# A graph-network layer on one core: GpSimd weighs the second chunk of fifteen last pairs instead of eleven, and TensorE turns the last softmax group's weights two steps further up

## The chip, the cores and the metric

The kernel runs on one core of one Trainium2 chip. The metric is the device time of one execution, in microseconds (us). Before the change it is 2135.72 us, the median of three runs (2134.32 to 2140.13). All times "at" some number are counted from the start of the span of the profiled execution.

## The reference, cut to what matters

One layer of a graph transformer over 6,250 nodes of 256 features, with 100,000 edges sorted by target node, followed by a linear-attention mix and a routed feed-forward network:

```python
xn = layernorm(x)
x  = x + gnn(xn, edges) + mix(xn)        # the change lies in gnn's edge part
x  = x + ffn(layernorm(x))               # on the better half of the nodes

# the edge part of gnn, four heads of 64:
score = sum(q_att[etype, col] * k[row], -1) * pri[etype] / 8
ex    = exp(score - segment_max(score, col)[col])
alpha = ex / segment_sum(ex, col)[col]
agg   = segment_sum(alpha[..., None] * v_msg[etype, row], col)   # per target node
```

## The kernel before, in words

The edge part takes the edges in chunks of 256 edges; a chunk lies in two halves of 128 edges, one edge to a partition. There are 440 chunks, handled as NPAIR = 220 pairs of two. Every engine has a program of its own with a loop over the steps p of the pairs, and each engine runs its program strictly in the order in which it is written; semaphores tie the programs together.

What is done to a pair, and by whom:

- GpSimd (`pool_program`, L2468 to L2478) issues four indirect DMAs per pair (L2477) that gather keys and values into a ring of 21 blocks. Behind the gathers of all 220 pairs, in the same program, stands its loop of `weigh` (L2480 to L2490).
- TensorE `expand(p)` (L983) copies the target nodes' queries to the edges. VectorE multiplies them with the keys (`product`, L2017) and sums each head (`score`, L2027).
- Eight pairs make a softmax group; there are SG = 28, the last of four pairs (216 to 219). For a group TensorE turns the scores (`turn_scores`), VectorE scans for the running maximum (`row_tops` L2035 and L2037, `chain_rows` L2045 to L2058, `shift_rows` L2063 to L2067), ScalarE takes the exponential (`group_weights`, L1372), TensorE turns it back (`turn_weights`, L1026), and ScalarE copies the weights beside the values in the ring (`put_weights`, L1380).
- The values are weighed, that is, multiplied per edge and head by their weight, eleven steps after a pair's scores. ScalarE does it in 8 activations of 64 columns per chunk (`weigh`, L1393). For pairs from SHARED on it weighs the first chunk only, and GpSimd weighs the second with one 128x512 multiplication per pair (L2487). SHARED is 209 before, so GpSimd weighs for pairs 209 to 219.
- Thirteen steps after the scores TensorE sums the edges of each target (`scatter`, L999: 4 float32 calls, which the profile shows as 8 matmuls), with a one-hot matrix that VectorE builds (`edge_targets`, L2074). Fourteen steps after, VectorE adds the sums to the accumulator (`add_chunk`, L2103). Two PSUM banks serve the sums, so a scatter waits until the add of two chunks before has emptied its bank. `scale_sums` (L2091) rescales at each group's start; `load_places` (L2079) reads addresses every fourth step.
- Between these, each program takes pieces of the mix (`next(work)`): VectorE's inverse square root (L1983, and L1516 to L1528, nine small operations in one chain) and the last addition (L1992, L1995) are the ones met below.

The last group is placed by hand. ScalarE takes its exponential in step LAST_EXP = 224 and puts its weights in step LAST_PUT = 227; TensorE turns them in step LAST_TURN = 225, which comes behind that step's `scatter` (of pair 212):

```python
if p >= SUM_LAG:
    scatter(p - SUM_LAG)          # SUM_LAG = 13
...
if p == LAST_TURN:
    turn_weights(SG - 1)          # waits for ScalarE's exponential
```

GpSimd's `weigh(p)` waits for the pair's gathers and for the weights of the pair's group:

```python
G.wait_ge(rows_in.sem(p), rows_in.done(p))
G.wait_ge(ex_put, 2 * p // GC + 1)      # pairs 200-207: 26, 208-215: 27, 216-219: 28
```

Of the kernel before, what the change touches and what calls it, by code (L numbers as in the profile page):

```python
# [36 lines left out]
SG = -(-NCH // GC)  # L37
NPAIR = -(-NCH // 2)
PG = GC // 2
ROWS = GC * HALF  # L40
SLOTS = ROWS + 2
WEIGH_LAG, TARGET_LAG, SUM_LAG, ADD_LAG = PG + 3, PG + 4, PG + 5, PG + 6
# [51 lines left out]

ROUNDS = {0: ((12, 16), (8, 16), (4, 16), (0, 16)), 1: ((12, 16), (8, 16), (4, 16), (0, 16)), 2: ((8, 32), (4, 16), (0, 16))}
RADIX = 32
SHARED = NPAIR - WEIGH_LAG
LAST_EXP, LAST_TURN, LAST_PUT = NPAIR + 4, NPAIR + 5, (SG - 1) * PG + WEIGH_LAG
PAD_ROWS = N * R // (3 * P) - 1
INV_PARTS = 4  # L100

# [149 lines left out]
def build(nc, x, src, dst, etype, ntype, kW, qW, vW, aW, att, msg, pri, skip, mWq, mWk, mWv, mWm,  # L251
# [409 lines left out]
    def tensor_program():  # L661
# [325 lines left out]
        def scatter(p):  # L987
            TE.wait_ge(targets_made, p + 1)
            for c in (2 * p, 2 * p + 1):
                if p < SHARED:  # L990
                    TE.wait_ge(weighed, c + 1)
                elif c % 2 == 0:
                    TE.wait_ge(weighed, 2 * SHARED + p - SHARED + 1)
                else:
                    TE.wait_ge(weighed_too, p - SHARED + 1)
                b, k = psum.take(SB, "sum", c)
# [200 lines left out]
    def scalar_program():  # L1197
# [189 lines left out]
        def weigh(c):  # L1387
            A.wait_ge(ex_put, c // GC + 1)
            for j in range(HALF):
                rows = values_of(c, j)  # L1390
                for h in range(H):
                    seg = rows[:, h * DK:(h + 1) * DK]
                    ins = A.activation(seg, seg, ACT.Copy, scale=rows[:, C + h:C + h + 1])  # L1393
            ins.then_inc(weighed, 1)
# [11 lines left out]
        for p in range(NPAIR + SUM_LAG):  # L1406
# [12 lines left out]
            next(work, None)  # L1419
            if WEIGH_LAG <= p < SHARED + WEIGH_LAG:  # L1420
                weigh(2 * (p - WEIGH_LAG) + 1)
# [987 lines left out]
    def pool_program():  # L2409
# [71 lines left out]
        def weigh(p):  # L2481

            G.wait_ge(rows_in.sem(p), rows_in.done(p))
            G.wait_ge(ex_put, 2 * p // GC + 1)
            pair = ring[:, HALF:2 * HALF, block_of(p) + 1, :]
            rows = pair[:, :, 0:C].rearrange("p l (h d) -> p l h d", h=H)
            G.tensor_tensor(out=rows, in0=rows, in1=pair[:, :, C:AW].unsqueeze(3).to_broadcast([P, HALF, H, DK]), op=ALU.mult).then_inc(weighed_too, 1)  # L2487

        for p in range(SHARED, NPAIR):
            weigh(p)  # L2490
# [329 lines left out]
```

## Time and profile before

| what | value |
|---|---|
| time, median of three runs | 2135.72 us (2134.32 to 2140.13) |
| the profiled execution's own time | 2138.12 us |
| its span, first to last instruction | 2136.9 us |
| TensorE matmuls busy | 1894.5 us (89%) |
| VectorE busy | 1655.1 us (77%) |
| ScalarE busy | 1460.7 us (68%) |
| GpSimd busy | 1198.8 us (56%) |
| mean granted TensorE clock | 0.962 |

The pair loops run from about 548 us to 1776 us; the steps that the change touches are those from step 216 on, after about 1711 us. A busy share over the whole span says little on these last steps, so the rows below are taken from them alone. A row of the timeline gives start, duration, engine, line, operation, output from input, the count of merged instructions and, in brackets, the idle time before it with its releaser. The granted clock 1.00 is TensorE's full 2.4 GHz, 0.50 is 1.2 GHz.

### The profile page before, as it was taken

The numbers are of one execution on the slowest core, as the hardware profiler recorded it, in microseconds if no ns is written. First come the engines' busy times: TensorE is split into PE (matmuls) and PEld (weight loads), VectorE is DVE, ScalarE is ACT, GpSimd is POOL, SyncE is SP. The second block draws the span as 40 slices with busy tenths as digits, with TensorE's granted clock in tenths as the row PEclk, the third lists the DMA queues.
The fourth block names the chain that finished last, engine by engine and source line by source line (L and its number), as shares of the span: only waits on it lengthen the run. The fifth ranks groups of instructions, "written<-read, shape, count | busy, mean of one in ns | idle before, by whom it ended". The sixth has DMA issues, their size and how long they took to land.

```text
span 2136.9 us, 37589 instructions
## 1 busy us (share of the span) xinstructions
PE 1894.5 (89%) x10412; PEld 1437.7 (67%) x10412; DVE 1655.1 (77%) x4094; ACT 1460.7 (68%) x4926; POOL 1198.8 (56%) x1218
## 2 busy tenths in 40 slices
PE   6999998998789999999999998999999973947999
PEld 5865555554577887777778777777777752635666
DVE  8857776655489999989999998998999975876511
ACT  7855555555368888888888887888888873733321
POOL 0033333432777777767777776776777741602565
PEclk9999999999799999999999999999999986967999
DMA  7958789899899999999999999999999926671321
GB/s 236 316 190 324 314 324 299 339 360 385 290 329 304 307 326 310 311 299 305 314 302 317 322 324 298 299 313 286 314 318 317 318 75 198 183 258 48 123 83 51
DMA packets 271463, 583.73 MB, mean 273 GB/s; under 512 B 45078, under 2 KB 185962, under 8 KB 264600
## 3 DMA queue, kind: packets, MB, share of 16 engines
q0 software_dynamic: 93936, 384.51, 51.8%
q1 hardware_dynamic: 177320, 196.82, 28.3%
q8 instruction: 87, 1.43, 0.3%
q14 instruction: 120, 0.98, 0.1%
HBM read 407.81 MB, written 176.99 MB: 274 GB/s over the span
## 4 chain that ended last, share of the span: by engine, by line
PE 61%; DVE 16%; issue 7%; ACT 5%; DMA 4%; POOL 4%; DVEq 2%; SPq 0%; POOLq 0%; ACTq 0%
PE bank L999 11%; PE bank L983 8%; PE bank L818 7%; PE bank L1191 4%; PE bank L797 4%; PE bank L1178 4%; PE bank L879 4%; POOL arena L2477 3%; PE bank L964 3%; ACT arena L1393 3%; PE bank L664 3%; DMA arena<-table,arena 2%; PE bank L1143 2%; PE bank L708 2%; PE bank L720 2%
## 5 line engine op out<-in xcount | busy, mean ns | idle before, releaser
L2477 POOL DMA_INDIRECT arena<-table,arena x880 | 866.1, 984 | 327.0 <-issue 252.0
L1393 ACT ACTIVATE arena<-arena 128x64 f32<-128x64 f32 x3432 | 839.7, 340 | 0.0
L999 PE MATMUL bank<-arena 128*128 128x260 f32 x1760 | 436.8, 391 | 42.7 <-DVE arena L2103 39.7
L999 PEld LDWEIGHTS bank<-arena 128*128 128x128 f32 x1760 | 322.5, 191 | 115.8 <-issue 69.7
L2017 DVE TENSOR_TENSOR arena<-bank,arena 128x512 f32<-128x512 f32 x440 | 300.8, 686 | 88.6 <-PE bank L983 58.0
L983 PE MATMUL bank<-arena 128*128 128x256 bf16 x2640 | 336.7, 276 | 6.9 <-DVE arena L2017 6.9
L983 PEld LDWEIGHTS bank<-arena 128*128 128x128 bf16 x2640 | 259.0, 99 | 63.6 <-DVE arena L2017 8.0
L2027 DVE TENSOR_REDUCE arena<-arena 128x16 f32<-128x1024 f32 x220 | 266.1, 1209 | 0.4 <-issue 0.2
L818 PE MATMUL bank<-arena 64*128 64x512 f32 x832 | 207.2, 613 | 16.1 <-DVE arena L1762 10.8
L1275 ACT COPY arena<-bank 128x512 f32<-128x512 f32 x260 | 148.9, 595 | 82.4 <-PE bank L818 82.0
L2103 DVE TENSOR_TENSOR arena<-arena,bank 128x260 f32 x440 | 184.3, 419 | 11.6 <-PE bank L999 6.7
L664 PE MATMUL bank<-arena 128*128 128x128 f32 x616 | 110.1, 289 | 75.9 <-DMA arena<-node_rows,arena 30.1
L664 PEld LDWEIGHTS bank<-arena 128*128 128x128 f32 x616 | 75.8, 146 | 113.4 <-issue 52.6
L818 PEld LDWEIGHTS bank<-arena 64*128 64x128 f32 x832 | 73.8, 185 | 115.9 <-ACT arena L1275 65.4
L2074 DVE TENSOR_TENSOR arena<-arena 128x512 f32<-128x512 f32 x220 | 151.5, 689 | 0.0
L2446 POOL DMA_INDIRECT q_parts<-arena x52 | 50.9, 979 | 157.0 <-DVE arena L1752 153.2
L1762 DVE COPY arena<-bank 128x512 f32<-128x512 f32 x156 | 107.2, 692 | 34.0 <-PE bank L818 29.9
L1493 ACT ACTIVATE arena<-bank,arena 128x512 f32<-128x512 f32 (+1 forms) x56 | 36.0, 643 | 130.8 <-PE bank L1178 130.3
L797 PEld LDWEIGHTS bank<-arena 128*128 128x128 f32 x832 | 96.9, 191 | 41.5 <-issue 40.6
L2421 POOL DMA_INDIRECT arena<-xn,arena x52 | 51.9, 998 | 121.7 <-DMA xn<-arena 106.2
L797 PE MATMUL bank<-arena 128*128 128x128 f32 x832 | 105.4, 279 | 11.8 <-issue 7.5
L2452 POOL DMA_INDIRECT table<-arena x52 | 51.0, 981 | 76.0 <-ACT arena L1275 63.9
(329 smaller groups left out, 3020.9 us busy)
## 6 DMA issues: line engine op xcount, KB each, us to landing
arena<-q_parts SPq DMA_DIRECT2D x440, 192.0 KB
arena<-chunk_rel SPq DMA_DIRECT2D x220, 128.0 KB, 5.5
arena<-table,arena POOLq DMA_INDIRECT x880, 5.2
node_rows<-arena SPq DMA_DIRECT2D x24, 512.0 KB, 6.4
xl_and_sum<-arena SPq DMA_DIRECT2D x3, 3072.0 KB, 11.5
arena<-in_x SPq DMA_DIRECT2D x12, 512.0 KB, 7.6
xn<-arena SPq DMA_DIRECT2D x12, 512.0 KB, 7.8
xT<-arena SPq DMA_DIRECT2D x12, 512.0 KB, 7.9
```

Of the source, the lines that this page charges most:

```text
L664: return TE.transpose(dst_ps, src_ap, ident)
L797: ins = TE.matmul(bank[b][:, m * P:(m + 1) * P], lhsT=Wkv[s % 2][:, c, m * P:(m + 1) * P], rhs=xgT[s % 2][:, c, :], start=c == 0, stop=c = ...
L818: TE.matmul(bank[b][:, :], lhsT=zT[s % 2][half, m, :], rhs=BD[m // CC][half, m % CC, :, :], start=True, stop=True).then_inc(full[b], 1)
L983: ins = TE.matmul(bank[b][:, j * C:(j + 1) * C], lhsT=oh[p % 2][:, (c % 2 * HALF + j) * P:(c % 2 * HALF + j + 1) * P], rhs=q3r[p % NQ3][:, ...
L999: ins = TE.matmul(bank[b][:, 0:AW], lhsT=so[p % 2][:, c % 2, j, :], rhs=values_of(c, j), start=j == 0, stop=j == HALF - 1)
L1275: A.copy(tabs[s % NTAB][:, :, m * P + h2 * DK:m * P + (h2 + 1) * DK], bank[b][:, :].rearrange("p (r n) -> p r n", r=R)).then_inc(empty[b], 1)
L1393: ins = A.activation(seg, seg, ACT.Copy, scale=rows[:, C + h:C + h + 1])
L2017: V.tensor_tensor(out=keys_of(c), in0=bank[b][:, :].rearrange("p (j n) -> p j n", j=HALF), in1=keys_of(c), op=ALU.mult).then_inc(empty[b], 1)
L2027: V.tensor_reduce(Sg[g % 2][:, :, 2 * at_:2 * at_ + 2, :].rearrange("p h c j -> p c j h"), ring[:, :, block_of(p), H:AW].rearrange("p (c j ...
L2074: V.tensor_tensor(out=so[p % 2].rearrange("p c j n -> p (c j) n"), in0=iota_row.unsqueeze(1).to_broadcast([P, 2 * HALF, P]), in1=relE[:, g ...
L2103: V.tensor_tensor(out=o, in0=acc[:, bass.ds(a_at[c % PLACES], AW)], in1=bank[b][:, 0:AW], op=ALU.add).then_inc(empty[b], 1)
L2477: G.indirect_dma_start(rows_of_pair(p, i % 2 * HALF + j), None, d_tab_rows[0:N * R, :], bass.IndirectOffsetOnAxis(ap=idxE[:, g, j, c:c + 1 ...
```

## The change

Two constants. GpSimd's loop over the second chunks begins at pair 205 instead of 209, and ScalarE leaves the second chunks of pairs 205 to 208 out (its loop of `weigh` and TensorE's waits use the same constant). TensorE's `turn_weights` of the last group stands behind the scatter of pair 210 (step 223) instead of that of pair 212 (step 225). ScalarE's places for the last exponential and the last put stay.

```diff
-SHARED = NPAIR - WEIGH_LAG
-LAST_EXP, LAST_TURN, LAST_PUT = NPAIR + 4, NPAIR + 5, (SG - 1) * PG + WEIGH_LAG
+SHARED = NPAIR - WEIGH_LAG - 4
+LAST_EXP, LAST_TURN, LAST_PUT = NPAIR + 4, NPAIR + 3, (SG - 1) * PG + WEIGH_LAG
```

## Rows read from the trace of the kernel before

**Rows 1.** Busy time of each engine and granted clock, in three stretches
```profile
core 0: us, PE busy (x) PEld busy (x) DVE busy (x) ACT busy (x) POOL busy (x), PEclk, DMA share, GB/s
1710.00:1738.76 28.76, 19.99 (x123) 15.79 (x121) 27.47 (x57) 23.67 (x99) 17.36 (x16) 0.97 0.41 129
1738.76:1751.00 12.24, 10.11 (x25) 7.66 (x26) 5.43 (x13) 8.87 (x37) 0.00 (x0) 0.50 0.00 1
1751.00:1776.00 25.00, 18.15 (x77) 13.05 (x76) 17.86 (x42) 8.01 (x34) 4.86 (x4) 1.00 0.02 6
```

**Rows 2.** The chain of work that ended last: start, us, what
```profile
1722.16 0.69 DVE arena L1995
...
1738.76 3.81 PE bank L999 x8
```

**Rows 3.** Waits from 1700 to 1776: total us, times, longest
```profile
PE bank L999 <- DVE arena L2103: 16.2, 9, 3.8
...
ACT arena L1380 <- PE bank L1026: 8.9, 1, 8.9
...
ACT arena L1372 <- DVE arena L2067: 0.9, 1, 0.9
...
PE bank L999 <- ACT arena L1393: 0.5, 1, 0.5
```

**Rows 4.** GpSimd's timeline: last gather, two batches, then three operations singly
```profile
1720.48 1.42 POOL L2477 DMA_INDIRECT arena<-table,arena  x1 [0.30 <-issue]
1729.52 8.11 POOL L2487 TENSOR_TENSOR arena<-arena 128x512 f32<-128x512 f32 x7 [7.62 <-ACT arena L1380]
1757.80 4.86 POOL L2487 TENSOR_TENSOR arena<-arena 128x512 f32<-128x512 f32 x4 [20.16 <-ACT arena L1380]
...
1730.52 1.05 POOL L2487 TENSOR_TENSOR arena<-arena 128x512 f32<-128x512 f32 x1
1731.52 1.49 POOL L2487 TENSOR_TENSOR arena<-arena 128x512 f32<-128x512 f32 x1
1736.55 1.09 POOL L2487 TENSOR_TENSOR arena<-arena 128x512 f32<-128x512 f32 x1
```

**Rows 5.** VectorE's timeline, steps 217 to 226
```profile
1722.77 0.35 DVE L2063 SCALAR_TENSOR_TENSOR arena<-arena,bank 128x128 f32<-128x128 bf16 x1
1723.16 0.36 DVE L2065 SCALAR_TENSOR_TENSOR arena<-arena,bank 128x128 f32<-128x128 bf16 x1
...
1730.75 1.36 DVE L2074 TENSOR_TENSOR arena<-arena 128x512 f32<-128x512 f32 x1
...
1736.65 1.12 DVE L2052 TENSOR_TENSOR arena<-arena 1x128 f32<-1x128 f32 x1
1737.81 0.15 DVE L2056 TENSOR_TENSOR arena<-arena 1x4 f32<-1x4 f32 x1
...
1752.05 0.43 DVE L2103 TENSOR_TENSOR arena<-arena,bank 128x260 f32 x1 [0.51 <-PE bank L999]
...
1753.36 0.16 DVE L1518 SCALAR_TENSOR_TENSOR arena<-arena 128x1 f32<-128x1 f32 x1
...
1754.53 0.16 DVE L1528 SCALAR_TENSOR_TENSOR arena<-arena 128x1 f32<-128x1 f32 x1
...
1759.31 1.26 DVE L1992 SCALAR_TENSOR_TENSOR arena<-arena 128x256 f32<-128x256 f32 x1
1760.61 1.15 DVE L1995 TENSOR_TENSOR arena<-arena 128x256 f32<-128x256 f32 x1
```

**Rows 6.** Three VectorE lines over the whole span: ns min/median/max
```profile
L2074 DVE TENSOR_TENSOR arena<-arena x220: 674/682/1462, 610.7 to 1771.9; 128x512 f32<-128x512 f32 x110
...
L2052 DVE TENSOR_TENSOR arena<-arena x28: 274/275/1122, 593.6 to 1736.7; 1x128 f32<-1x128 f32 x28
...
L1992 DVE SCALAR_TENSOR_TENSOR arena<-arena x49: 471/478/1261, 602.3 to 1759.3; 128x256 f32<-128x256 f32 x49
```

**Rows 7.** TensorE's timeline: the last turn, and the last three scatters
```profile
1757.12 0.27 PE L1026 MATMUL bank<-arena 128*128 128x128 f32 x1
...
1769.42 5.67 PE L999 MATMUL bank<-arena 128*128 128x260 f32 x24 [1.52 <-DVE arena L2103]
```

## The prediction, made before the changed kernel was run

> **What bounds the kernel now.** I read the page first, for the busy shares, and then left it: TensorE at 89% is a mean over stages, and the change touches only the last fifteen pairs, some 65 us. I cut that stretch out by windows. From 1710 to 1738.76 us VectorE works 27.47 of 28.76 us; ScalarE works 23.67 and TensorE 19.99 [rows 1]. From 1738.76 to 1751 TensorE works 10.11 of 12.24 us at a granted clock of 0.50, its lower level of 1.2 GHz, after it had stood idle 3.8 us [rows 1, 3]. From 1751 on the two hand over to each other: 18.15 and 17.86 of 25 us. The chain of waits agrees: it runs through VectorE's lines, and reaches TensorE where the scatter of pair 208 runs at half clock, 3.81 us [rows 2] where three at full clock take 5.67, or 1.89 each [rows 7]. The waits name who holds whom: TensorE's scatters wait 16.2 us for VectorE's adds and 0.5 us for ScalarE's weighing; ScalarE waits 0.9 us for the last exponential's input and 8.9 us for TensorE's last turn [rows 3]. So the engine relieved of work, ScalarE, holds nobody, and VectorE holds the end.
>
> **What GpSimd does to VectorE.** The operation whose count the change moves is GpSimd's 128x512 multiplication. Eleven ran before, in two batches, each directly after a put of weights [rows 4]. Beside them VectorE's operations with two SBUF operands stretch: the one-hot build (L2074) took 1.36 us at 1730.75 against a median of 0.68; L2052, one partition of 128 elements, took 1.12 against 0.28; L1992 took 1.26 against 0.48 [rows 5, 6]. The single rows show how. GpSimd's operation at 1730.52 lasts to 1731.57; L2074 begins at 1730.75 and ends at 1732.11, so it ran its 0.6 us behind that operation; the next GpSimd operation, at 1731.52, is stretched in turn from 1.05 to 1.49 us. L2052 begins at 1736.65, GpSimd's last of the batch runs 1736.55 to 1737.64, and L2052 ends at 1737.77 [rows 4, 5]. So the two take turns, one whole operation each. Operations of VectorE that read PSUM beside SBUF (L2103, L2017, L2035) are not stretched there. Each GpSimd operation can thus delay VectorE by up to 1.05 us, if VectorE has an operation of that kind to issue.
>
> **The change, part by part.**
>
> *ScalarE loses 4 chunks*, 32 activations. It holds nobody in this stretch [rows 3]. The exponential of the last group waits for VectorE already, and the put of group 26 comes behind a mix piece that waits for TensorE. I take 0; the ends are 0 and -0.5, TensorE's whole wait for it.
>
> *GpSimd gains pairs 205 to 207 in a batch of their own.* Their weights were put a group earlier, so only the program order holds them: the last gather ends at 1721.90, with 0.3 us of issue the batch begins at 1722.2 [rows 4]. VectorE is then in L1995 (1722.16 to 1722.85), then L2063 and L2065 [rows 2, 5], all with two SBUF operands. Step by step: the first GpSimd operation waits for L1995 and runs 1722.85 to 1723.89; L2063 waits for it and ends at 1724.2; the second runs to 1725.25; L2065 waits and ends at 1725.6. Before, it ended at 1723.52. The third runs beside lines that read PSUM. Delay 2.0 us, straight on the chain, since VectorE has no idle time there and the scatter of pair 205 waits for its next add. Ends: 0, if the operations fell beside PSUM lines, and 3.2, three whole operations. TensorE gets pair 205's product at about 1723.9, before its delayed scatter asks for it.
>
> *The next batch has eight operations instead of seven* (pair 208 in front). It starts behind the same put, so it stands to VectorE's lines as before, and the eighth runs about 1737.65 to 1738.7, where VectorE has L2056 and L2058 (0.15 us each, two SBUF operands) [rows 5]. L2056 waits for it: +0.9 us; L2058 is then free. Ends 0 and 1.05. This lies in TensorE's 3.8 us gap [rows 3] and lengthens it.
>
> *The turn moves from 1757.12 to behind the scatter of pair 210*, which ends just before the add that it releases at 1752.05 [rows 5, 7]: 5.2 us earlier. The exponential is ready long before (ScalarE then idles 8.9 us for the turn [rows 3]), and the turn itself is 0.27 us [rows 7], so TensorE loses 0.1 to 0.3 us that VectorE's next lines cover. ScalarE's put and its first chunks of pairs 216 to 219, and GpSimd's last four operations, all come 5.2 us earlier. Scatters wait 0.5 us in all for ScalarE's products and none is listed for GpSimd's [rows 3], so being earlier is worth 0. But GpSimd's four operations (4.2 us unhindered) now meet other lines of VectorE. They leave L1992 and L1995 at 1759.3 to 1761.8 [rows 5]. These fall back from 1.26 and 1.15 us to 0.48 [rows 6] and about 0.38 (an estimate, half of the 0.69 of a 512-wide L1995 [rows 2]): -1.55 us of the wait before the scatter of pair 214. They now begin at about 1752.5, beside a one-hot build and the inverse square root: seven dependent operations of one column with two SBUF operands, from L1518 at 1753.36 to L1528 at 1754.53, one each 0.2 us [rows 5]. Taking turns, GpSimd's first waits for L2074 and ends at 1754.1, then one small operation, then GpSimd to 1755.2, and so on: the fourth ends at 1757.5, four small ones follow, and the root ends at 1758.4 instead of 1754.69, +3.7 us. The adds of pair 211 stand behind the root, and TensorE's scatter of pair 212 behind them. Net +2.15. Ends: -1.55, if one-column operations do not take turns, and +2.65, four operations of 1.05 less the 1.55. No row shows a one-column operation beside GpSimd; the nearest, L2052 with one partition, waited in full, so I take the upper working.
>
> That small an operation could be thought to slip in. The Trainium skill, "SBUF — State Buffer", section "Who interferes with whom", says that the shared port pair is held for the whole instruction and that issue order, not the operation's shape, decides who blocks. By that rule the root is delayed by 3.7 us and the part is +2.15; if the wait went by size, it would be -1.55. L2052's row agrees with the rule for one partition; no row here shows one column.
>
> **Sum**: 2.0 + 0.9 + 2.15 = +5.05 us on the path; the stages after 1776 us start from VectorE's last add and move with it. On the profiled execution's own 2138.12 us (span 2136.9, 1.2 us around it) that is 2143.2. That execution lies 2.4 us above the median of the three runs, inside their spread, so I put the sum on the median: 2135.72 + 5.05 = 2140.8 us.
>
> **The rivals.**
>
> *A second fall of TensorE's clock (slower still).* TensorE idled 3.82 us before pair 208 and the clock then went to 0.50 until 1751 [rows 1, 3]. My delays lengthen the idle before pair 205's scatter by 2.0 us and that before pair 212's by 3.7. If the clock falls there, each scatter at 1.2 GHz costs 3.81 - 1.89 = 1.9 us more; with two of them uncovered by VectorE, +3.8: 2144.6. For it: such an idle is as long as the one that was followed by a fall. Against: VectorE is the later one around these steps and covers part.
>
> *GpSimd's early end pays (not slower).* Place: the root at 1753 to 1755. If VectorE's one-column operations do not wait for GpSimd, the last part is -1.55 instead of +2.15, and the sum is +1.35: 2137.1; should the batch at 1722 also fall beside PSUM lines, -0.65: 2135.1. It decides at L1518's duration beside GpSimd: 0.16 against about 1 us. For it: no row shows such a small operation waiting. Against: L2052.
>
> *ScalarE's relief pays (faster).* If the work taken off ScalarE let TensorE's gap of 3.8 us shrink until the clock does not fall, two scatters win 1.9 each: with nothing lost, 2131.9. Against: that gap ends at an add of VectorE, not at ScalarE.
>
> **How the numbers follow.** Forecast 0.52 (2138.0 to 2143.5: the ends of single terms), second fall 0.17, GpSimd's early end 0.20, ScalarE's relief 0.08, an undetermined rest 0.03. The range 2133.5 to 2146.0 reaches from the lower ends (0 + 0 - 1.55, and 0.7 us of the runs' spread) nearly to the upper ends with the second fall (3.2 + 1.05 + 2.65 + 3.8 = 10.7), and leaves under 2 in 10 out. 0.3% is 6.4 us, about what a measurement tells from no change here. Above 2142.1 lie a quarter of the forecast (0.13) and most of the second fall (0.13): slower 0.26. Below 2129.3 lies half of the relief: faster 0.04. Within: 0.70.
>
> **What would show it.** Right: three GpSimd operations from about 1722 with L2063 and L2065 near 1.1 to 1.4 us; eight in the next batch with L2056 near 1 us; the last four from about 1752 plus the shift, three of the small root operations near 1 us each, and L1992 and L1995 back under 0.5 us. Wrong: the root's lines at 0.16 beside GpSimd, a VectorE with idle time at 1722 to 1730, scatters waiting for ScalarE or GpSimd, or another count of scatters at 1.2 GHz.

## The result, and the profile after

The changed kernel takes 2144.74 us (median of 7 runs, 2141.7 to 2146.0); the kernel before, beside it on the same chips, 2138.44 us (2134.32 to 2141.91). The ratio is 1.0027, 95% interval [1.0017, 1.0038]: 6.3 us slower, where +5.05 was forecast. The profiled executions differ less, 2141.7 against 2138.12 us: that of the changed kernel is the fastest of its seven, that of the kernel before lies near its median. So I cut out the stretch that the change can reach: from the start of the one-hot build of step 217 (L2074) to the first line behind the last add (L2145). It is 55.28 us before and 60.98 after, +5.70. What lies ahead of it was 0.61 us shorter in the changed kernel's trace and what lies behind it 1.49, by chance of the execution, since the code is the same there: 5.70 - 0.61 - 1.49 = 3.60, the difference of the two spans.

Cut at the same lines of VectorE and scatters of TensorE in both traces, the windows give the stages. First the kernel before (the number after the stretch is its length, the one before the last two the granted clock):

```profile
1720.41:1723.76 3.35, 3.02 (x28) 2.71 (x25) 3.09 (x8) 1.19 (x5) 1.42 (x1) 1.00 0.63 202
1723.76:1733.00 9.24, 8.25 (x47) 6.87 (x48) 8.82 (x15) 7.46 (x34) 3.48 (x4) 1.00 0.14 45
1733.00:1738.76 5.76, 1.94 (x11) 1.33 (x9) 5.43 (x11) 5.76 (x26) 4.63 (x5) 0.87 0.00 0
1738.76:1754.72 15.96, 12.84 (x36) 9.44 (x36) 8.22 (x26) 8.87 (x37) 0.00 (x0) 0.62 0.00 1
1754.72:1762.24 7.52, 4.09 (x18) 3.04 (x18) 5.83 (x9) 4.81 (x22) 4.44 (x4) 1.00 0.00 1
1762.24:1775.69 13.45, 11.32 (x48) 8.24 (x48) 8.92 (x20) 3.20 (x14) 0.42 (x1) 1.00 0.03 10
```

Then the changed kernel, cut at the same places:

```profile
1719.80:1726.69 6.89, 3.01 (x27) 2.70 (x25) 6.63 (x9) 2.29 (x9) 4.47 (x4) 1.00 0.31 97
1726.69:1736.30 9.61, 9.05 (x46) 7.67 (x47) 8.53 (x16) 3.56 (x16) 2.48 (x3) 0.82 0.13 43
1736.30:1743.48 7.18, 2.30 (x12) 1.66 (x11) 6.90 (x11) 7.18 (x32) 6.69 (x7) 1.00 0.00 0
1743.48:1760.81 17.33, 11.36 (x37) 8.43 (x37) 11.11 (x25) 12.11 (x53) 4.56 (x4) 0.80 0.00 0
1760.81:1767.33 6.52, 5.26 (x17) 3.94 (x17) 4.07 (x9) 2.45 (x11) 0.00 (x0) 0.74 0.00 0
1767.33:1780.78 13.45, 11.32 (x48) 8.23 (x48) 8.92 (x20) 0.00 (x0) 0.00 (x0) 1.00 0.03 10
```

Stage by stage the change adds 3.54, 0.37, 1.42, 1.37, -1.00 and 0.00 us. In the first, third and fourth VectorE's busy time grows by about as much or more (3.09 to 6.63, 5.43 to 6.90, 8.22 to 11.11) although it issues the same operations, one more counted or less at a cut. TensorE's matmuls stay the same.

GpSimd's timeline after, where [rows 4] had batches of seven and four:

```profile
1719.87 1.42 POOL L2477 DMA_INDIRECT arena<-table,arena  x1 [0.30 <-issue]
1721.32 3.05 POOL L2487 TENSOR_TENSOR arena<-arena 128x512 f32<-128x512 f32 x3
1733.82 9.17 POOL L2487 TENSOR_TENSOR arena<-arena 128x512 f32<-128x512 f32 x8 [9.45 <-ACT arena L1380]
1755.62 4.56 POOL L2487 TENSOR_TENSOR arena<-arena 128x512 f32<-128x512 f32 x4 [12.64 <-ACT arena L1380]
```

VectorE's lines beside these three batches, answering to [rows 5]:

```profile
1720.64 4.42 DVE L1992 SCALAR_TENSOR_TENSOR arena<-arena 128x256 f32<-128x256 f32 x2 [0.16 <-issue]
1725.09 0.69 DVE L1995 TENSOR_TENSOR arena<-arena 128x512 f32<-128x512 f32 x1
...
1741.11 0.89 DVE L2056 TENSOR_TENSOR arena<-arena 1x4 f32<-1x4 f32 x1
1742.03 0.97 DVE L2058 TENSOR_TENSOR arena<-arena 1x4 f32<-1x4 f32 x1
...
1756.38 0.15 DVE L1516 TENSOR_SCALAR arena<-arena 128x1 int32<-128x1 int32 x1
1756.57 0.63 DVE L1518 SCALAR_TENSOR_TENSOR arena<-arena 128x1 f32<-128x1 f32 x1
1757.23 0.97 DVE L1522 TENSOR_TENSOR arena<-arena 128x1 f32<-128x1 f32 x1
1758.23 0.97 DVE L1526 SCALAR_TENSOR_TENSOR arena<-arena 128x2 f32<-128x2 f32 x1
1759.24 0.96 DVE L1522 TENSOR_TENSOR arena<-arena 128x1 f32<-128x1 f32 x1
...
1765.90 0.48 DVE L1992 SCALAR_TENSOR_TENSOR arena<-arena 128x256 f32<-128x256 f32 x1
1766.41 0.43 DVE L1995 TENSOR_TENSOR arena<-arena 128x256 f32<-128x256 f32 x1
```

The reader is to see four things. The two L1992 of step 217 took 4.42 us together, the first alone 4.02, and the lines behind them nothing extra: the batch of three passed as a whole in front of VectorE. The last two operations of the next batch met two lines of four elements, L2056 and L2058, 0.15 us each before. Four lines of the inverse square root, of one or two columns, each waited for one GpSimd operation, 0.63 to 0.97 us instead of 0.16; L1516, which reads one tensor, did not. And L1992 and L1995 of step 226 are back at 0.48 and 0.43.

One row of TensorE must be read with care. The scatters of pairs 205, 208 and 212 begin after idle times of 4.4 to 4.9 us:

```profile
1727.25 3.43 PE L999 MATMUL bank<-arena 128*128 128x260 f32 x8 [4.44 <-DVE arena L2103]
...
1743.48 3.49 PE L999 MATMUL bank<-arena 128*128 128x260 f32 x8 [4.88 <-DVE arena L2103]
...
1761.38 5.26 PE L999 MATMUL bank<-arena 128*128 128x260 f32 x16 [4.41 <-ACT arena L1393]
```

The last names ScalarE's weighing. That names only the semaphore's engine: ScalarE had weighed pair 212's chunk by 1745.9, in its row of four chunks from 1738.15, and the scatter begins 0.14 us after VectorE's add of 1760.81 to 1761.24 ended, as it does behind every such add. It was VectorE again.

### The profile page after: what moved, and what is told of

It reads as the page before. It is cut to its first block, busy times and chain, and to the rows that moved or that the text cites. A ratio compares the mean times of both kernels' runs of the same rounds, so it can differ in the third digit from the quotient of the medians.

```text
span 2140.5 us, 37565 instructions
## 1 busy us (share of the span) xinstructions
PE 1890.9 (88%) x10412; PEld 1437.1 (67%) x10412; DVE 1659.7 (78%) x4094; ACT 1453.4 (68%) x4894; POOL 1202.8 (56%) x1222
## 4 chain that ended last, share of the span: by engine, by line
PE 61%; DVE 16%; issue 8%; POOL 5%; DMA 4%; ACT 3%; DVEq 2%; SPq 0%; POOLq 0%; ACTq 0%
PE bank L999 11%; PE bank L818 7%; PE bank L983 7%; POOL arena L2477 4%; PE bank L1191 4%; PE bank L797 4%; PE bank L1178 4%; PE bank L879 4%; PE bank L964 3%; PE bank L664 3%; PE bank L1143 2%; DMA arena<-table,arena 2%; PE bank L708 2%; PE bank L720 2%; ACT arena L1393 2%
## 5 line engine op out<-in xcount | busy, mean ns | idle before, releaser
L999 PE MATMUL bank<-arena 128*128 128x260 f32 x1760 | 441.2, 394 | 47.4 <-DVE arena L2103 40.7
L999 PEld LDWEIGHTS bank<-arena 128*128 128x128 f32 x1760 | 326.2, 193 | 121.7 <-issue 73.4
L2074 DVE TENSOR_TENSOR arena<-arena 128x512 f32<-128x512 f32 x220 | 150.8, 685 | 0.0
```

The lines of the kernel that those rows point to most:

```text
L999: ins = TE.matmul(bank[b][:, 0:AW], lhsT=so[p % 2][:, c % 2, j, :], rhs=values_of(c, j), start=j == 0, stop=j == HALF - 1)
L2074: V.tensor_tensor(out=so[p % 2].rearrange("p c j n -> p (c j) n"), in0=iota_row.unsqueeze(1).to_broadcast([P, 2 * HALF, P]), in1=relE[:, g ...
```

## The experiments

The theory: GpSimd's multiplications hold up VectorE's operations that read two tensors of the buffer; when they fall decides what they cost. The rivals: the turn's own place, a late product from GpSimd, ScalarE's load. Whole times spread by up to 0.4% on either side of their median, and what lies behind the stretch, the same code everywhere, took 359.7 to 363.7 us in the twelve traces; so both are given, the ratio with its 95% interval. The stretch is 55.28 us before. It was traced once per kernel, and e6, which held up nothing at the place in question, differs from that by 0.74 us: differences below a microsecond say little.

| run | what is changed | ratio to before [interval] | stretch, us |
|---|---|---|---|
| (the change) | share from pair 205, turn in step 223 | 1.0027 [1.0017, 1.0038] | 60.98 |
| e1 | share from 205 alone | 1.0027 [1.0012, 1.0042] | 61.57 |
| e2 | turn in 223 alone | 1.0009 [0.9994, 1.0024] | 56.25 |
| e3 | the change, first batch held | 1.0014 [0.9997, 1.0031] | 57.87 |
| e4 | before, three dummy products | 1.0023 [1.0007, 1.0039] | 61.72 |
| e5 | share from 216 | 0.9982 [0.9970, 0.9994] | 52.30 |
| e6 | before, three memsets | 0.9996 [0.9981, 1.0011] | 54.54 |
| e7 | before, one dummy product | one run | 58.46 |
| e8 | share from 212 | 0.9985 [0.9971, 1.0000] | 52.29 |
| e9 | e4, behind a wait | one run | 58.55 |
| e10 | share from 212, both batches held | 0.9974 [0.9962, 0.9986] | 50.66 |

**e1, the share alone, and e2, the turn alone.**

```diff
 # e1                                    # e2, from the kernel before
-SHARED = NPAIR - WEIGH_LAG
+SHARED = NPAIR - WEIGH_LAG - 4
-LAST_EXP, LAST_TURN, LAST_PUT = NPAIR + 4, NPAIR + 5, ...
+LAST_EXP, LAST_TURN, LAST_PUT = NPAIR + 4, NPAIR + 3, ...
```

> The kernel before, with GpSimd's share from pair 205 on, and TensorE's last turn left in step 225. Theory (GpSimd's three early and one added operation hold up VectorE): in the changed kernel the batch of three cost 3.5 us (VectorE's L1992 waited for all of it) and the eighth operation of the next batch 1.45; so +3.5 to +5.5 us, about +4.5, with L1992 again near 4 us at 1721 and L1992 and L1995 at 1760 stretched as before. Rival A (the earlier turn is what costs): 0 to +1 us. Rival B (TensorE waits for GpSimd's products of pairs 205 to 208): the same time as the theory, but scatters released by L2487.

> The kernel before, with TensorE's last turn in step 223 and GpSimd's share left at pair 209. Theory: GpSimd's last four operations move to VectorE's inverse square root (+2.9 us there in the changed kernel) and leave L1992 and L1995 (-1.5), so +0.5 to +2.5 us, about +1.5, the root's one-column lines near 1 us each. Rival (one-column operations were held up by something of the larger share): root at 0.16 us each and -1.5 us. The two halves together should give the changed kernel's +6.3.

The share alone gives all of the measured loss, +6.29 us in the stretch, with the two L1992 at 4.41 us; its scatters wait 20.8 us for VectorE and none for GpSimd. The turn alone gives +0.97, in time not told from no change, with the root's lines at 0.63, 0.97, 0.97 and 0.96 us, so they are held up without the larger share too. Rivals A and B and e2's rival fall. The halves do not add up: 6.29 + 0.97 is 1.6 more than 5.70. The clock differs, as the stretch's row of e1 shows, then those of the changed kernel and of the kernel before:

```profile
1722.50:1784.07 61.57, 43.57 (x185) 33.22 (x182) 45.06 (x86) 27.58 (x116) 18.50 (x16) 0.83 0.06 20
```

```profile
1719.80:1780.78 60.98, 42.31 (x184) 32.63 (x182) 46.15 (x86) 27.59 (x116) 18.21 (x16) 0.89 0.06 20
```

```profile
1720.41:1775.69 55.28, 41.46 (x185) 31.63 (x182) 40.32 (x86) 31.29 (x132) 14.39 (x12) 0.88 0.07 22
```

Between the two levels, 1.00 and 0.50, a mean of 0.83 over 61.57 us is 2 x 0.17 x 61.57 = 20.9 us at the lower one, against 13.4 in the changed kernel: TensorE was slower in e1 where it was the late one.

**e3, the same work, the first batch held.** GpSimd waits until L2067 of group 26, behind which VectorE reads PSUM for some lines.

```diff
+        G.wait_ge(shifted, SG - 1)
         for p in range(SHARED, NPAIR):
             weigh(p)
```

> The changed kernel, with one wait more in front of GpSimd's first weighing: it waits until VectorE has shifted the rows of group 26 (L2067). The same work is done by the same engines; only the batch of three begins some 1 to 3 us later, beside VectorE's lines that read PSUM and the one-input sum of the scores. Theory (what counts is which VectorE lines GpSimd meets): L1992 back to 0.48, the batch costs 0 to 1 us instead of 3.5, so +2.5 to +4 us against the kernel before. Rival (three operations of GpSimd cost their time wherever they stand, or the scatter of pair 205 waits for the later product): +5 to +7 us, with a scatter released by L2487.

The three operations took 3.05 us again, but beside other lines:

```profile
1722.03 3.05 POOL L2487 TENSOR_TENSOR arena<-arena 128x512 f32<-128x512 f32 x3 [2.02 <-DVE arena L2067]
```

```profile
1719.34 0.88 DVE L1992 SCALAR_TENSOR_TENSOR arena<-arena 128x256 f32<-128x256 f32 x2 [0.16 <-issue]
1720.26 0.69 DVE L1995 TENSOR_TENSOR arena<-arena 128x512 f32<-128x512 f32 x1
...
1725.04 0.68 DVE L2074 TENSOR_TENSOR arena<-arena 128x512 f32<-128x512 f32 x1
```

No line of VectorE is stretched beside them, and the stretch falls by 3.11 us, from 60.98 to 57.87: the first batch's loss is one of place. In time the ratio of 1.0014 lies inside the expected range; its interval reaches just below 1.

**e4, e6, e7, three products, three memsets, one product.** ScalarE and TensorE do what they did before; GpSimd's additions (cut short here, without the waits that keep these buffers safe) read weights of the mix and write to buffers no longer in use.

```diff
+        for lo_ in (lo_spare, lo_spare + 512, lo_xTs + CC * MW):   # e7: the first alone
+            G.tensor_tensor(out=..., in0=W1..., in1=W1..., op=ALU.mult)   # e4, e7
+            G.memset(view(lo_, 512), 0.0)                                 # e6
         for p in range(SHARED, NPAIR):
```

> The kernel before, with three multiplications of 128x512 added on GpSimd behind its last gather; they read weights of the mix and write to buffers that are no longer used. Nobody waits for them, and ScalarE weighs what it weighed. Theory (GpSimd's reading alone holds up VectorE): the batch of three costs what it cost in the changed kernel, +2 to +4 us, L1992 near 4 us. Rival (what costs is the work's move from ScalarE to GpSimd, by the semaphores or by TensorE's order): 0.

> As the three dummies, but GpSimd writes zeros (three memsets of 128x512) and reads nothing. If reading the buffer is what holds up VectorE's two-operand lines: L1992 at 0.48 and the stretch from step 217 to the end of the sums as in the kernel before, 55.3 us; the time 0 to +1 us. If any GpSimd operation does it: L1992 stretched by the memsets' own time, and 1 to 6 us more.

> One dummy multiplication instead of three. Three held L1992 up for their whole 3.05 us, though in the later batches the two took turns. If a batch that follows the last gather without a gap is passed as a whole: L1992 near 1.5 to 2.4 us with one, so the delay goes with the count. If L1992 waits for something else there: 4 us again.

Lines lie two further down in these kernels, so L1994 is L1992. With three products nobody waits for:

```profile
1725.98 4.41 DVE L1994 SCALAR_TENSOR_TENSOR arena<-arena 128x256 f32<-128x256 f32 x2 [0.16 <-issue]
```

With three memsets; they ran beside the second L1994 and beside L1997, which is L1995:

```profile
1726.75 0.88 DVE L1994 SCALAR_TENSOR_TENSOR arena<-arena 128x256 f32<-128x256 f32 x2 [0.17 <-issue]
1727.67 0.69 DVE L1997 TENSOR_TENSOR arena<-arena 128x512 f32<-128x512 f32 x1
```

```profile
1727.40 1.48 POOL L2495 MEMSET arena<- 128x512 f32 x3
```

With one product:

```profile
1724.83 2.42 DVE L1994 SCALAR_TENSOR_TENSOR arena<-arena 128x256 f32<-128x256 f32 x2 [0.16 <-issue]
```

So the loss needs no moved work: GpSimd's products, which read the buffer, make it, and memsets, which only write, do not. It grows with the count, 1.54 us over 0.88 for one product and 3.53 for three, that is 1.0 us for each and about half a us besides.

The stretch of e4 grew by 6.44 us, more than the hold of 3.53. TensorE's scatter of pair 205 tells why, first in the kernel before, then in e4 (L1001 is L999):

```profile
1724.33 2.05 PE L999 MATMUL bank<-arena 128*128 128x260 f32 x8 [0.90 <-DVE arena L2103]
```

```profile
1732.58 3.80 PE L1001 MATMUL bank<-arena 128*128 128x260 f32 x8 [4.43 <-DVE arena L2105]
```

It stood idle longer and then ran at a granted clock of 0.50 instead of 1.00; over the whole stretch TensorE was busy 44.42 us instead of 41.46. All five traces in which VectorE is held there (the changed kernel, e1, e4, e7, e9) show this scatter at 2.72 to 3.81 us after an idle of 2.44 to 4.44; those of the kernel before and of e2, e3, e5, e8 and e10 show 2.05 after 0.90 to 0.92. In e6 it followed without idle and took 1.92.

**e9, the three products behind a wait.** Why did three pass as a whole, when the later batches took turns?

```diff
+        G.wait_ge(dve_step, ...)      # VectorE's first L1992 of step 217 has ended
         for lo_ in (lo_spare, lo_spare + 512, lo_xTs + CC * MW):
```

> The three dummies again, but the batch waits until VectorE has ended the first of the two L1992 of step 217; before, it followed the last gather without a gap and held the first L1992 up for all three. If a batch that starts from a wait takes turns with VectorE: the second L1992, L1995 and L2063 or L2065 each wait for one operation, and the lines from L1992 to L2065 take 1.5 to 2.5 us more than the 2.3 us of the kernel before. If three in a row always go first where VectorE waits with L1992: one line near 3.5 us, +3 us or more.

VectorE's timeline; lines lie six further down (L1998 is L1992, L2001 is L1995, L2069 and L2071 are L2063 and L2065):

```profile
1725.09 0.88 DVE L1998 SCALAR_TENSOR_TENSOR arena<-arena 128x256 f32<-128x256 f32 x2 [0.16 <-issue]
1726.00 1.41 DVE L2001 TENSOR_TENSOR arena<-arena 128x512 f32<-128x512 f32 x1
1727.34 1.13 DVE L2069 SCALAR_TENSOR_TENSOR arena<-arena,bank 128x128 f32<-128x128 bf16 x1
1728.50 1.01 DVE L2071 SCALAR_TENSOR_TENSOR arena<-arena,bank 128x128 f32<-128x128 bf16 x1
1729.54 0.29 DVE L2073 TENSOR_TENSOR arena<-bank,arena 128x128 f32<-128x128 f32 x1
```

Now they take turns: L2001, L2069 and L2071 each wait for one product. From L1998's start to L2073's are 4.45 us, against 2.30 between L1992 and L2067 before (1721.25 to 1723.55): +2.15. GpSimd's rows in e9, then its products in e4, where the last gather ran from 1725.21 to 1726.64:

```profile
1724.32 1.43 POOL L2483 DMA_INDIRECT arena<-table,arena  x1 [0.30 <-issue]
1725.77 3.59 POOL L2500 TENSOR_TENSOR arena<-arena 128x512 f32<-128x512 f32 x3
```

```profile
1726.66 3.04 POOL L2495 TENSOR_TENSOR arena<-arena 128x512 f32<-128x512 f32 x3
```

By these stamps the wait held nothing back. The first L1998 had ended at 1725.58, and the products began 0.02 us behind the gather, as in e4. Yet the first L1998 took no longer than alone, where the first L1994 of e4 was held although it would have ended by 1726.46. So what held it was in force some 0.2 us before the product's stamp, while the gather was still running, and the wait prevented that.

**e5 and e8, a smaller share.** If VectorE is the late one and ScalarE has room, the share should shrink.

```diff
-SHARED = NPAIR - WEIGH_LAG
+SHARED = (SG - 1) * PG               # e5: pairs 216 to 219
+SHARED = NPAIR - WEIGH_LAG + 3       # e8: pairs 212 to 219
```

> The kernel before, with GpSimd weighing the second chunks of pairs 216 to 219 alone (11 pairs become 4); ScalarE takes seven chunks more, some 14 us of its time, and TensorE's turn stays in step 225. Theory (VectorE is the late one, ScalarE has room): the batch of seven at 1730 is gone, so L2074, L2037 and L2052 go back to 0.68, 0.42 and 0.28 us (2.8 us), TensorE's idle of 3.8 us shrinks to about 1 and its clock does not fall (up to 3 us more): -3 to -6 us. Rival (ScalarE's relief is what the share was for): ScalarE becomes the late one, scatters are released by L1393, and it is 0 to +6 us.

> The kernel before, with GpSimd's share from pair 212 on (eight pairs): four operations in the batch at 1730 instead of seven, ScalarE with three chunks more (6 us). Theory: two of the five stretched lines are left, -1 to -4 us with TensorE's shorter idle. Rival (ScalarE late): 0 to +2.

Both are faster, by 0.18% and 0.15% (the interval of e8 reaches 1), and 3.0 us shorter in the stretch. One detail of e5's expectation failed: TensorE's idle before pair 208 fell from 3.8 to 2.3 us, not 1, and its scatter still ran at the lower clock:

```profile
1743.89 3.68 PE L999 MATMUL bank<-arena 128*128 128x260 f32 x8 [2.29 <-ACT arena L1393]
```

ScalarE is named here, but as above it had long been done: pair 208's two chunks are the first of the four that it weighs from 1736.08 on, in 7.75 us, and the scatter begins 0.14 us behind the end of VectorE's add. Later in e5 ScalarE was late once, by 0.53 us, before a scatter at 1767.61, and the last batch begins only at 1767.81, because ScalarE puts the last weights late; a build (L2074, 1.17 us) and L2093 (1.00 instead of 0.16) are held there instead. The clock has a part in these gains: its mean in the stretch is 0.93 in e5, e8 and e10 and 0.88 before, about 7 us at the lower level instead of 13.

**e10, the share of eight, both batches held.** The four operations of pairs 212 to 215 wait for VectorE's last `chain_rows`, behind which VectorE waits for TensorE; the last four wait for the last L1995.

```diff
+SHARED = NPAIR - WEIGH_LAG + 3
+        G.wait_ge(chained, SG)
         for p in range(SHARED, NPAIR):
+            if p == (SG - 1) * PG:
+                G.wait_ge(mix_base, MG)
             weigh(p)
```

> GpSimd's share from pair 212 on, TensorE's turn in step 225, and two waits on GpSimd: its first four operations wait for VectorE's last chain_rows (VectorE then idles some 3 us for TensorE's carry), its last four for VectorE's last L1995. Theory (what costs is which VectorE lines GpSimd meets, and when): L2074, L2037 at step 220 and L1992, L1995 at step 226 back to 0.68, 0.42, 0.48, 0.43; against the share of eight without waits, which was 3.0 us shorter than the kernel before in the stretch, 1 to 3 us more: -4 to -6 us against the kernel before. Rival (the products come too late for TensorE): scatters released by L2487, -2 us or less.

It has the lowest ratio, 0.9974 of the kernel before (2137.82 against 2142.38 us beside it; the interval overlaps those of e5 and e8), and is 4.62 us shorter in the stretch. The first of its two GpSimd batches, and VectorE's lines that were stretched before:

```profile
1738.94 4.52 POOL L2487 TENSOR_TENSOR arena<-arena 128x512 f32<-128x512 f32 x4 [14.79 <-DVE arena L2058]
```

```profile
1732.99 0.69 DVE L2074 TENSOR_TENSOR arena<-arena 128x512 f32<-128x512 f32 x1
1735.01 0.42 DVE L2037 TENSOR_TENSOR_SCAN arena<-arena 128x128 f32<-128x128 bf16 x1
...
1738.21 0.28 DVE L2052 TENSOR_TENSOR arena<-arena 1x128 f32<-1x128 f32 x1
...
1758.21 0.48 DVE L1992 SCALAR_TENSOR_TENSOR arena<-arena 128x256 f32<-128x256 f32 x1
1758.72 0.43 DVE L1995 TENSOR_TENSOR arena<-arena 128x256 f32<-128x256 f32 x1
```

All are at their undisturbed times; no scatter waits for L2487. The last four products met two later builds instead (L2074, 0.78 and 1.17 us).

## Why the prediction was right, point by point

- **Who is late.** Right: VectorE. ScalarE's four chunks less bought nothing that shows (no scatter of e1 waited for ScalarE, and e4 loses as much in the stretch with ScalarE's work untouched), and e5 and e8 gain although they give ScalarE more.
- **The batch of three.** Right in cause, too small in size: 2.0 was forecast, 3.54 measured. The step that failed is "the first GpSimd operation waits for L1995" and the turns after it. The prediction put 0.3 us of issue between the last gather and the batch; the batch began 0.03 us behind the gather, at 1721.32, and the first L1992, which had begun at 1720.64, waited for all three. So L2063 and L2065 stayed at 0.35 and 0.36 us, where 1.1 to 1.4 had been named as a sign. In e9, where the two took turns, the cost was +2.15, near the 2.0 worked out, though three lines waited there and not two; e3 shows that the loss goes where the batch meets other lines.
- **The eighth operation.** +0.9 forecast, +1.42 in its stage. L2056 waited for the seventh operation, which ended at 1741.99, and L2058 for the eighth. The seventh alone did the same to L2056 (0.88 or 0.89 us) in e4, e6, e7 and e9, which have seven, but not in the kernel before, and e3, with eight, held L2056 alone: about half of the 1.42 is where the batch stood, not the operation more.
- **The turn.** Forecast +3.7 on the root and -1.55 on L1992 and L1995. The root's end to the add behind it moved by 2.88 (L1518's start stands 3.21 us later than in the kernel before, the add of pair 211 6.09), since the first operation was past its middle when L1518 began (0.63 us) and the next three lines waited 0.8 us each, not 1.0. Of the -1.55 only 1.00 came out, as the scatters of pairs 212 and 213 ran at the lower clock (5.26 us for two, 3.8 at full). Net +1.9 against +2.15. The rule on such small operations held: each of the four waited until a GpSimd operation ended.
- **The clock.** Left out of the sum, and named as a rival; another count of scatters at 1.2 GHz also stood among the signs of being wrong, and it came: the clock fell three times, before pairs 205, 208 and 212, instead of once. But in these two traces the time at the lower level did not grow: 2 x 0.12 x 55.28 = 13.3 us before, 13.4 after, in shorter pieces. The fourth stage won by it: from 0.62 to 0.80, TensorE's busy time fell from 12.84 to 11.36, about -1.5, which with the root's +2.88 is the stage's +1.37. In the second stage the fall cost 0.7. So the rival's +3.8 did not come in this trace, the changed kernel's fastest execution. In e1 and e4, with the same hold, 20.9 and 21.0 us lay at the lower level, and TensorE was busy 2.1 and 3.0 us longer than before. How much of the median's 6.3 us is the clock stays open.
- **Sum.** 3.54 + 1.42 + 2.88 - 1.00 makes 6.84, the clock's share and one hit less in the second stage (L2074 at 0.99 instead of 1.36) take it to 5.70. The forecast 5.05 was close partly by luck: terms erred in both directions, and the clock, left out, happened to cost little in this trace.

## What to carry to other kernels

An engine that helps out can hurt a third one: before GpSimd takes elementwise work over, look at which VectorE operations with two buffer operands run beside it and whether VectorE is the late one there; TensorE's idle behind such a hold can bring its clock down as well. If so, give the work back to an idle engine, or hold it by one wait until VectorE reads PSUM or waits itself. Moving a release earlier where nobody waits for it only moves the collision.

## What was not expected of the hardware

Three GpSimd products directly behind a gather held one VectorE operation for all of their 3.05 us, which began 0.68 us before the first of them by its stamp (1720.64 and 1721.32) and takes 0.48 by itself; the same three, told to wait for the end of that operation, began by their stamps as soon behind the gather and let VectorE in after each (e9). One product behind the gather cost 1.54, half a us more than its own 1.06 us. So the hold begins earlier than the product's stamp; why three then pass together was not settled. Three memsets of the same shape, 1.48 us, held nothing. And an operation on four elements in one partition waits as long as one of 128x512: 0.89 us for L2056.
